# Linear attention with a ternary layer: carried values as 32x32 tiles in four PSUM banks, keys and quantisation moved into the value phase

**Trace summary.** How to read it: one execution, slowest core, us unless ns; L and a number is a source line. 1 busy time by engine, 2 the same in 40 slices (tenths; PEclk the granted TensorE clock), 3 DMA queues, 4 the chain that set the end, 5 groups by cost and what they waited for, 6 DMA issues and landing times.

```text
span 2252.0 us, 56672 instructions
## 1 busy us (share of the span) xinstructions
PE 2160.3 (96%) x20818; PEld 1255.2 (56%) x20818; DVE 1865.1 (83%) x3146; ACT 1229.9 (55%) x2103; POOL 1384.2 (61%) x1245
## 2 busy tenths in 40 slices
PE   5999999999999999999999999999999999999998
PEld 3555555555555555555555555555555555555554
DVE  7878888888888888888888888788888888888886
ACT  4556545556555565555565455555555654555653
POOL 4656566665566565666655665656666556756556
PEclk8999999999999999999999999999999999999999
DMA  3343224442234432244422344422444223444223
GB/s 118 95 114 79 71 76 112 112 112 68 60 97 112 112 90 73 62 112 112 112 75 62 87 112 112 104 63 60 111 112 112 75 65 84 112 112 108 67 58 106
DMA packets 166794, 208.35 MB, mean 93 GB/s; under 512 B 15984, under 2 KB 114416, under 8 KB 166768
## 3 DMA queue, kind: packets, MB, share of 16 engines
q1 hardware_dynamic: 166768, 208.01, 35.2%
HBM read 72.68 MB, written 34.60 MB: 48 GB/s over the span
## 4 chain that ended last, share of the span: by engine, by line
PE 58%; DVE 21%; SPq 9%; issue 4%; DMA 4%; ACT 3%; DVEq 0%; POOL 0%; POOLq 0%
PE ps_p L827 15%; PE ps_o L827 15%; SPq L277 9%; DVE phi_q L660 8%; PE ps_y L998 6%; PE ps_p L933 6%; PE ps_o L977 5%; PE ps_y L992 5%; DVE z_cum L680 4%; DMA q_stack<-xn 3%; DVE z_cum L669 3%; PE ps_t L792 3%; DVE a_sb L723 2%; PE ps_t L882 2%; PE ps_kv L957 2%
## 5 line engine op out<-in xcount | busy, mean ns | idle before, releaser
L378 POOL TENSOR_TENSOR k_lo<-phi_k,k_hi 128x512 f16<-128x512 f32 x128 | 166.1, 1298 | 357.7 <-ACT k_hi L466 357.7
L723 DVE TENSOR_TENSOR a_sb<-ps_p,causal 128x512 f32<-128x512 f32 x512 | 325.7, 682 | 40.6 <-PE ps_p L933 40.1
L392 POOL TENSOR_TENSOR y_lo<-y_sb,y_hi 128x512 f16<-128x512 f32 x128 | 148.4, 1160 | 320.4 <-ACT y_hi L529 320.4
L478 ACT ACTIVATE phi_e<-ps_p,g_neg 128x512 f32<-128x512 f32 x256 | 175.4, 685 | 215.1 <-PE ps_p L827 215.1
L669 DVE TENSOR_TENSOR_SCAN z_cum<-phi_k,z_carry 128x512 f32<-128x512 f32 x128 | 236.8, 1850 | 8.1 <-DVE phi_k L660 0.5
L378 POOL TENSOR_TENSOR xn<-phi_q,xn 128x512 f16<-128x512 f32 x128 | 164.9, 1289 | 125.2 <-ACT xn L466 125.2
L933 PE MATMUL ps_p<-q_stack,k_stack 96*128 96x128 f16 x2048 | 180.4, 221 | 52.5 <-DMA q_stack<-xn 35.2
L660 DVE SCALAR_TENSOR_TENSOR phi_k<-phi_e,phi_scale,phi_z 128x512 f32<-128x512 f32 x128 | 99.1, 774 | 124.7 <-ACT phi_e L483 124.7
L539 ACT ACTIVATE qt<-ps_t 128x512 f16<-128x512 f16 x128 | 75.7, 592 | 231.6 <-PE ps_t L947 231.5
L480 ACT ACTIVATE phi_z<-ps_p,phi_scale,g_qk 128x512 f32<-128x512 f32 x256 | 197.4, 771 | 0.0
L827 PE MATMUL ps_p<-xt_hi,wk_hi 128*128 128x512 f16 x512 | 194.8, 380 | 2.0 <-DVE wp_lo L631 2.0
(11 more groups left out here) (172 smaller groups left out, 5431.0 us busy)
## 6 DMA issues: line engine op xcount, KB each, us to landing
q_stack<-xn SPq DMA_DIRECT2D x384, 128.0 KB, 2.4
x_in<-in_L_attn_x_dram SPq DMA_DIRECT2D x32, 1024.0 KB, 7.9
k_stack<-k_hi SPq DMA_DIRECT2D x256, 128.0 KB, 2.4
z_cum<-den_rows SPq DMA_DIRECT2D x128, 256.0 KB, 4.9
out_dram<-xb SPq DMA_DIRECT2D x32, 1024.0 KB, 4.4
k_stack<-k_lo SPq DMA_DIRECT2D x128, 128.0 KB, 2.4
q_stack<-in_L_attn_Wq_dram SPq DMA_DIRECT2D x1, 1024.0 KB, 7.4
q_stack<-in_L_attn_Wk_dram SPq DMA_DIRECT2D x1, 1024.0 KB, 9.6
```

The lines of the kernel that those rows point to most:

```text
L378: pool.tensor_tensor(lo[:, m, :], phi[:, m, :], hi[:, m, :], ALU.subtract).then_inc(lo_ready, 1)
L392: pool.tensor_tensor(y_lo[:, j % 2, :], y_sb[:, 0, :], y_hi[:, j % 2, :], ALU.subtract).then_inc(ylo_ready, 1)
L478: act.activation(phi_e[:, m % 2, :], ps_p[m % 2][:], ACT.Relu, scale=g_neg[:, w:w + 1]).then_inc(parts, 1)
L723: dve.tensor_tensor(a_sb[:, m, :].rearrange("p (h n) -> p h n", h=HPB), ps_p[m % 2][:].rearrange("p (h n) -> p h n", h=HPB), causal[:, :]. ...
```

**Starting point.**

| what | before |
|---|---|
| median of 3 runs (lowest, highest) | 2257.92 us (2255.67, 2261.26) |
| profiled execution, its span | 2253.84 us, 2252.0 us |
| PE busy, share of the span | 2160.3 us, 96% |
| DVE, POOL, ACT busy | 83%, 61%, 55% |
| mean granted TensorE clock, share of full speed | 0.995 |
| chain that ended last | PE 58%, DVE 21%, SPq 9%, issue 4%, DMA 4%, ACT 3% |
| reload of the reciprocals (z_cum<-den_rows), median from issue to landing | 4.9 us |
| DVE quantising one tile of u: maximum, four small operations, rounding | 0.68, 0.14 to 0.17 each, 0.49 to 1.16 us |
| DVE masking one step of scores, mean | 682 ns |
| DVE reciprocal of den, 128x512 | 3.35 us |

**Reference program.**

```python
xn = _layernorm(x)
q, k, v = xn @ Wq.T, xn @ Wk.T, xn @ Wv.T              # heads of 32, chunks of 128
phi_q, phi_k = elu(q) + 1.0, elu(k) + 1.0
kv = einsum('bhncd,bhnce->bhnde', phi_k, vh)
S_prev, Z_prev = sums of kv, phi_k over the chunks before
A = where(tril, einsum('bhncd,bhnsd->bhncs', phi_q, phi_k), 0.0)
num = einsum('bhncs,bhnse->bhnce', A, vh) + einsum('bhncd,bhnde->bhnce', phi_q, S_prev)
den = A.sum(-1) + einsum('bhncd,bhnd->bhnc', phi_q, Z_prev) + EPS
attn = (num / den) @ Wp.T + bp
u = xn @ hadamard                                       # 512 x 512
scale = clip(max(abs(u), axis=-1), 1e-05) / 7
ffn = (clip(round(u / scale), -8, 7) * scale) @ ternary(weight).T
out = x + attn + ffn
```

**Modification.** The state is no longer spread into a block diagonal: each head's carried values are a 32x32 state times 32 rows of queries, 16 matmuls a chunk, into four PSUM banks by head; the output columns come out grouped by head, so Wp's columns are put in that order at the start, on POOL. All four key transposes move from the chunks into the value phase, and so does the quantisation of u, two tiles at a time, both pairs ahead of the first mask on DVE. The denominators use 128 partitions x 64 columns in place of 128 x 512 with each head's row eight times. The division of a chunk now comes before the masks of the next, and the carried values wait for the division of the chunk before.

```diff
+        ps_yy = ctx.enter_context(nc.psum_tensor("ps_y", [P, HPB, E], F32))
+        ps_y = [ps_yy[:, h, :] for h in range(HPB)]
+        ps_t, ps_o = bank("ps_t"), bank("ps_o")
         ps_p = [bank("ps_p0"), bank("ps_p1")]
...
+        ps_qt = ps_t[:].bitcast(F16)[:, 0:E]
+        ps_kv_mid, ps_kv_end = ps_t[:, E // 2:E // 2 + KC * HEAD_DIM], ps_y[3][:, 0:KC * HEAD_DIM]
+        ps_x = [ps_t, *ps_p, ps_t]
+        ps_tern = [ps_t[:], ps_y[3]]
+        ps_k = [ps_y[3], ps_t[:]]
+        ps_den, ps_ws = ps_y[2], ps_y[2]
+        ps_w = [ps_o[:], *ps_y]
+        ps_v, ps_u = [ps_y[0], ps_y[1]], [ps_o, ps_p[0]]
+        def column_tile(h, m):
+            return slice((m - h) % KC * HEAD_DIM, ((m - h) % KC + 1) * HEAD_DIM)
...
+                for copy in range(2):
+                    sp.dma_start(den_rows[copy * KC * HPB:(copy + 1) * KC * HPB, :]
+                                 .rearrange("r (s n) -> (r s) n", s=DEN_PARTS), den[:]).then_inc(inv_stored, 16)
+                sp.wait_ge(inv_stored, 32 * (i + 1))
+                for c in range(KC):
+                    sp.dma_start(den_inv[c * HEAD_DIM:(c + 1) * HEAD_DIM, :, :],
+                                 den_rows[c * HPB:c * HPB + KC * HPB:HPB + 1, :].unsqueeze(0)
+                                 .broadcast_to([HEAD_DIM, HPB, GROUP])).then_inc(inv_loaded, 16)
...
+                            pool.tensor_copy(wp_out[:, k, h, c0:c1, :],
+                                             wp_in[:, k, m0:m0 + c1 - c0, h, :]).then_inc(wp_sorted, 1)
...
+                values(0)
+                phi_high(0, KC - 1)
+                hadamard_odd(0)
+                hadamard_odd(1)
+                values(1)
+                act.wait_ge(den_full, i + 1)
+                wait(act, inv_stored, 32 * i)
+                act.activation(den[:], ps_den[:, 0:DEN_COLS], ACT.Identity, bias=eps_scaled[:, 0:1]).then_inc(den_ready, 1)
+                hadamard_odd(2)
+                hadamard_odd(3)
+                values(2)
                 keys_by_token(0)
...
+                keys_by_token(1)
+                values(3)
+                keys_by_token(2)
+                keys_by_token(3)
...
+                def quantise(pair):
+                    at = TILES // 2 * i + pair
+                    both_t = slice(2 * pair, 2 * pair + 2)
+                    for t in (2 * pair, 2 * pair + 1):
+                        dve.wait_ge(u_sums, 2 * (TILES * i + t + 1))
+                        dve.tensor_reduce(u_abs[:, t:t + 1], u_round[:, t, :], AXIS.X, ALU.max,
+                                          apply_absolute_value=True).then_inc(u_peak, 1)
+                    dve.wait_ge(u_peak, 2 * (at + 1))
+                    if pair == 0:
+                        wait(dve, ffn_drained, TILES * i)
+                    dve.tensor_scalar(u_max[:, both_t], u_abs[:, both_t], HAD / X_SCALE, ABS_MIN,
                                       ALU.mult, ALU.max).then_inc(u_small, 1)
...
+                    dve.wait_ge(u_small, 4 * at + 1)
+                    dve.reciprocal(u_inv[:, both_t], u_max[:, both_t]).then_inc(u_small, 1)
+                    dve.tensor_scalar(tok_scale[:, both_t], u_max[:, both_t], 1.0 / Q_MAX, None,
                                       ALU.mult).then_inc(u_small, 1)
-                    dve.tensor_scalar(tok_scale[:, t:t + 1], u_max[:, t:t + 1], 1.0 / Q_MAX, None,
+                    dve.wait_ge(u_small, 4 * at + 2)
+                    dve.tensor_scalar(u_mul[:, both_t], u_inv[:, both_t], Q_MAX * HAD / X_SCALE, None,
                                       ALU.mult).then_inc(u_small, 1)
...
+                    dve.wait_ge(u_small, 4 * at + 4)
+                    for t in (2 * pair, 2 * pair + 1):
+                        dve.tensor_scalar(u_round[:, t, :], u_round[:, t, :], u_mul[:, t:t + 1], ROUND,
+                                          ALU.mult, ALU.add).then_inc(u_ready, 1)
+                butterfly(0)
+                butterfly(1)
+                dve.wait_ge(den_ready, i + 1)
+                dve.reciprocal(den[:], den[:]).then_inc(inv_ready, 1)
+                butterfly(2)
+                quantise(0)
+                butterfly(3)
+                quantise(1)
...
+                def add_kv(j, ps_kv):
+                    dve.wait_ge(kv_full, TILES * i + j + 1)
+                    dve.wait_ge(s_ready, 5 * i + j + 1)
+                    wait(dve, y_full, TILES * i + j)
+                    dve.tensor_tensor(s_sum[:, (j + 1) % 2, :, :], ps_kv.rearrange("p (c n) -> p c n", c=KC),
+                                      s_sum[:, j % 2, :, :], ALU.add).then_inc(s_ready, 1)
                 mask_scores(0, 0)
                 mask_scores(0, 1)
                 for j in range(TILES):
+                    if j >= 2:
+                        add_projections(i, j - 2)
                     mask_scores(j, 2)
                     mask_scores(j, 3)
...
+                    if j == TILES - 1:
+                        if not last:
+                            low_part(i + 1, 0)
+                        divide(j)
+                        if not last:
+                            for t in range(1, TILES):
+                                low_part(i + 1, t)
+                        add_kv(j, ps_kv_end)
+                        add_projections(i, j - 1)
+                    else:
+                        if j == 2 and not last:
+                            dve.wait_ge(ln_stats, 10 * (i + 1) + TILES)
+                        add_kv(j, ps_kv_mid)
+                        if j == 1 and not last:
+                            layer_norm_stats(i + 1, 0)
+                            layer_norm_stats(i + 1, 1)
+                        if j == 2 and not last:
+                            layer_norm_variance(i + 1)
+                        divide(j)
                         mask_scores(j + 1, 0)
                         mask_scores(j + 1, 1)
...
+                        if j == 1 and not last:
+                            layer_norm_stats(i + 1, 2)
+                            layer_norm_stats(i + 1, 3)
...
+                    for s in range(DEN_PARTS):
+                        for m in range(KC):
+                            mm = pe.matmul(ps_den[m * HEAD_DIM:(m + 1) * HEAD_DIM, 0:DEN_COLS],
+                                           den_sel[:, s * HEAD_DIM:(s + 1) * HEAD_DIM],
+                                           qz[:, m, s * DEN_COLS:(s + 1) * DEN_COLS],
+                                           start=(s == 0), stop=(s == DEN_PARTS - 1), skip_group_check=True)
...
+                project_v(0)
+                hadamard(0)
+                hadamard(1)
+                project_v(1)
+                denominators()
+                hadamard(2)
+                hadamard(3)
+                project_v(2)
                 transpose_k(0)
...
+                transpose_k(1)
+                project_v(3)
+                transpose_k(2)
+                transpose_k(3)
...
+                def key_values(j, ps_kv):
+                    if j == TILES - 1:
+                        pe.wait_ge(y_ready, TILES * (i + 1))
+                    else:
+                        pe.wait_ge(qt_ready, TILES * i + j + 1)
+                    pe.wait_ge(s_ready, 5 * i + j + 1)
+                    for m in range(KC):
+                        for h in range(HPB):
+                            hc = slice(m * P + h * HEAD_DIM, m * P + (h + 1) * HEAD_DIM)
+                            mm = pe.matmul(ps_kv[h * HEAD_DIM:(h + 1) * HEAD_DIM, m * HEAD_DIM:(m + 1) * HEAD_DIM],
+                                           k_tok[:, j, hc], v_tok[:, j, hc],
+                                           start=True, stop=True, skip_group_check=True)
+                    mm.then_inc(kv_full, 1)
+                def carried_values(j):
+                    pe.wait_ge(had_done, 1)
+                    pe.wait_ge(s_ready, 5 * i + j + 1)
+                    if j:
+                        pe.wait_ge(y_ready, TILES * i + j)
+                    for m in range(KC):
+                        for h in range(HPB):
+                            rows = slice(h * HEAD_DIM, (h + 1) * HEAD_DIM)
+                            pe.matmul(ps_yy[column_tile(h, m), h, cols(j)], s_sum[rows, j % 2, m, :],
+                                      phi_q[rows, m, cols(j)], start=True, stop=False, skip_group_check=True)
+                def chunk_values(j):
+                    for m in range(KC):
+                        pe.wait_ge(a_ready, KC * (TILES * i + j) + m + 1)
+                        for h in range(HPB):
+                            mm = pe.matmul(ps_yy[column_tile(h, m), h, cols(j)],
+                                           v_tok[:, j, m * P + h * HEAD_DIM:m * P + (h + 1) * HEAD_DIM],
+                                           a_sb[:, m, h * CHUNK:(h + 1) * CHUNK],
+                                           start=False, stop=True, skip_group_check=True)
+                    mm.then_inc(y_full, 1)
...
```

(153 more changed lines are left out.)

158 lines of the change are left out of this document (50 added, 108 removed).

**Predicted.** PE, busy 96% of the span, bounds the kernel. New stalls of 5.1 us less 4.3 us give +0.8 us a group, 25 us over 32 groups, less about 15, plus some for sorting Wp: about 2268 us, range 2180 to 2310.

**After the run.** Change in run time: +5.2%.

The changed kernel takes 2375.99 us (median of 4, 2373.76 to 2379.47) against 2258.3 us before: a ratio of 1.0525, 95% interval 1.051 to 1.054, so 118 us slower. The profiled execution has a span of 2371.7 us, and its mean granted clock is 0.963, where it was 0.995.

The account below looks back on a forecast made before the run.

Parts of the forecast that it names:

- 5.1 us of new stalls: PE waits added per group: 3.7 us at the first mask, 1.1 us at the first division, 0.3 us at later DVE couplings.
- 4.3 us of saved work and old stalls: Time leaving PE's path per group: key transposes, cheaper carried values on narrow tiles, and old stalls.
- 0.8 us more a group: Net of new stalls and savings on PE's path, 25 us over 32 groups.
- 3.7 us for the first mask: Chunk phase: scores for steps 2 and 3 wait as DVE finishes both quantisations first, mask at about 980.5, before at 976.9.
- 1.1 us for the division ahead of chunk 1's masks: First division, now before chunk 1's masks on DVE, costs PE another 1.1 us a group.
- 0.3 us for the rest: Later couplings of PE to DVE in a group cost 0.3 us.
- 1.3 us for three key transposes: Three transposes of 0.44 us move into the value phase, where PE waited 1.06 us anyway; about 1.3 us saved a group.
- 2.4 us for narrow tiles: Carried values fall from 0.99 us a chunk to an estimated 0.4 us if tiles on different rows run side by side.
- 0.5 us of old stalls: Existing stalls on PE's path vanish, 0.5 us a group.
- the reload of the reciprocals: 4.9 us behind the same queue, it allows the first division no earlier than about 984 in any case.
- The credit for a less loaded POOL: About 15 us off the whole kernel, since POOL no longer builds a block diagonal beside DVE.
- The rounding of 0.49 us: A DVE rounding said to take 0.49 us alone and up to 1.16 beside POOL, given for the 15 us credit.

**Why the prediction was right in its direction and wrong in its size.**

The main cause of the 118 us: the change puts two long waits of DVE ahead of work that PE needs at once, the quantisation of the second pair of u tiles ahead of the first mask, and the return of the reciprocals ahead of chunk 1's masks. PE idles 3.2 us a group on the first, and around its end the granted clock drops to half. With the quantisation put behind chunk 1's first two masks, and chunk 0's division not waiting for the reciprocals, the kernel took 2264.0 us, 112 us less than the changed one and 0.28% more than before.

The forecast added 5.1 us of new stalls to a group, took off 4.3 us of saved work and old stalls, and priced the clock at nothing: 0.8 us more a group. (Two of its terms are 0.1 us off its own figures: 1.3, 2.4 and 0.5 make 4.2, and 976.9 to 980.5 is 3.6, not 3.7. The two cancel.) Averaged over 28 of the 32 groups of each trace, a group grew by 3.8 us, from 68.6 to 72.4: 4.8 us of idle time of PE in the chunks and 1.5 us of half-clock work, less 2.5 us saved. So two steps failed: the clock that was left out, and the saving that was put too high. Point by point, with figures from one group in the middle of the span, which grew by 4.48 us (68.45 to 72.93):

- **The stalls were forecast well.** The forecast was 3.7 us for the first mask, 1.1 us for the division ahead of chunk 1's masks and 0.3 us for the rest. Measured were 3.21, 0.57 and 0.65 us, 4.43 us in all, so the sum came out better than its two smaller parts, and that is partly luck. The reasoning held too: DVE waited for POOL's fourth butterfly and quantised before it masked. The early quantisation alone, put into the kernel before, brought a wait of 5.43 us and 2461.3 us.
- **The clock was left out: the first step that failed.** The sum priced idle time as the idle time alone. Behind it the granted clock stood at 0.50, and PE's busy time in the chunks was 29.67 us; in the kernel without the two waits it was 27.15 us at 1.00. So 2.52 us of that group are half-clock work; it is one of the groups with the longer fall, and the average is 1.5 us. Filling 2.98 us of the idle time with matmuls whose result is not used kept the clock at 1.00 and took the kernel from 2376.0 to 2330.2 us: some 46 us of the 118 are the clock's, with the mask as late as ever.
- **The saving was put too high: the second step that failed.** The forecast took off 1.3 us for three key transposes (the first of the four was in the value phase already), 2.4 us for narrow tiles and 0.5 us of old stalls. PE's work in the chunks fell by 2.46 us (29.61 to 27.15, both at full clock) and not by 3.7; the old idle time was 0.65 us; and the transposes were not free in the value phase, where they were to fill a wait of 1.06 us: the stretch ahead of the chunks grew by 0.64 us. That leaves about 2.5 us, 1.8 us a group less than forecast, or some 58 us over 32 groups. The narrow tiles themselves were near the forecast: 16 matmuls of 32x32 took 0.43 us of PE's chain (start to next start), against 0.99 us for four of 128x128. What took the other 1.2 us of work was not isolated.
- **Tiles on different rows run side by side.** The 0.43 us show it, since as many matmuls of the chunk's own values, whose 128x32 tiles take all the rows and so can share only columns, took 1.0 us. The Trainium skill says so on its page "TensorEngine Tiling (Array Packing)", sections "Key Properties" and "Gotcha 1: PSUM Pressure": tiles work independently, and different row tiles write to different PSUM banks. The trace agrees on the first, with its 0.43 us; the kernel keeps to the second, and no run here shows what happens otherwise.
- **The gates were two, and the first hides the second.** The prediction named the reload of the reciprocals as a second gate. In the changed kernel its wait does not show, since the division waits for PE. With the quantisation alone moved back, the division stood 3.23 us on the reload, PE 2.56 us on the mask behind it, and only 36 us came back (2339.8 us). Without that wait too, another 76 us came back.
- **The credit for a less loaded POOL did not come.** 15 us were taken off because roundings would run without POOL beside them. The second pair did, at 0.44 us each, but the first took 1.16 us each, with POOL busy on residuals and butterflies: 3.19 us for the four, against 3.13 us before. The rounding of 0.49 us that the prediction called alone had an operation of POOL beside it as well (996.43 to 996.92, POOL's from 996.58).
- **The division's order was not the cause.** Moved behind the next chunk's masks with the quantisation left early, the kernel took 2457.2 us, slower still, with a second fall of the clock in the group.

The remaining gap is small: at full clock and without the two long waits, the work saved on PE (2.46 us a group) is taken up by shorter waits (2.76 us in place of 0.65) and a longer value phase. Whether the kernel would beat the one before with the reciprocals sent off earlier was not tried, and the reload's wait was not removed alone. The split of the 112 us between clock and wait is not exact, since removing a wait removes its clock loss as well.

On the clock, the Trainium skill's page "TensorE: Matmul & The Clock Gate", section "What's actually happening", says that the throttled state is the default and "activity releases the throttle". This trace agrees: the stretches of work behind the idle time stood at 0.50, and later ones at 1.00.

**What to carry to other kernels.**

Moving work off the critical engine gains only if what replaces it on the other engines does not stand ahead of that engine's next input: look, for each in-order engine, at what comes before the operation that the bottleneck waits for, and at the waits of that operation's neighbours. Where the profile shows a recurring idle stretch on TensorE (here 2.6 to 3.2 us a group), look at the granted clock behind it and price the half-clock work as well; a run with the idle time filled by matmuls whose result is not used tells the two apart. Work that moves to another stage is free there only as far as it fills a wait: here a wait of 1.06 us shrank to 0.21 us, and the stage still grew by 0.64 us. Where one wait is removed, look for the next gate on the same path before the gain is booked.

**What the runs showed of the hardware that was not expected.**

- In the changed kernel a wait of 3.2 us for the first mask, in a stretch with PE busy 1.60 of 5.00 us, was followed by a granted clock of 0.50 for 3.4 or 6.8 us in 30 of 31 groups. With the second pair quantised later, a wait of 2.56 us was followed by a stretch of 3.00 us at 0.50.
- The fall does not come at a fixed place in the gap. In one group of the changed kernel it came 0.46 us before PE was busy again (1028.57 against 1029.03). In the kernel with the second pair quantised later the clock still stood at 1.00 over the 2.60 us that hold the idle time (943.4 to 946.0) and fell 0.88 us after PE had started again (946.86 against 945.98). In both, the slow matmuls stand behind the gap.
- With the division moved, the clock fell a second time in the group, to 0.57 on average over 4.00 us, behind a stretch with PE busy 2.13 of 3.00 us in which no single wait was longer than 0.54 us.
